# GRU step of a four-layer graph network: state parts and five groups of bias columns get semaphores of their own, compared with one value

### What is the reference?

```python
def step(h, pi):                       # 1250 times, H = 512
    ph = h @ W_hh.T + b_hh
    r = jax.nn.sigmoid(pi[:H] + ph[:H])
    z = jax.nn.sigmoid(pi[H:2 * H] + ph[H:2 * H])
    n = jnp.tanh(pi[2 * H:] + r * ph[2 * H:])
    h_new = (1.0 - z) * n + z * h
    return (h_new, h_new)
```

### What was edited?

The counters `gru_state0/1`, which went up twice a step, become `gru_high0/1` and `gru_low0/1`, which go up once. `gru_put0` (once a step, after columns r, z, n of half 0) becomes `gru_put_r0` and `gru_put_nz0`, and `gru_put1` (three times a step) becomes `gru_put_r1`, `gru_put_n1` and `gru_put_z1`. All waits of TensorE in a step then compare with t + 1. TensorE's first pairs of a step wait for column r alone; the wait for n and z follows four pairs later, and n goes ahead of z. VectorE forms t + 2 once at the head of a step for the two low parts. Outside the loop, semaphores of an earlier stage, once per execution, are merged into two counters (`plan`, `plan_turned`).

```diff
@@ gpsimd, in the loop
-                        pool.wait_ge(s(f"gru_state{c}"), 2 * t + 3)
+                        pool.wait_ge(s(f"gru_high{c}"), t + 2)
                         pool.wait_ge(s(f"gru_upd{c}"), t + 1)
@@ tensor, in the loop
-                    pe.wait_ge(s("gru_state0"), 2 * t + 1)
-                    pe.wait_ge(s("gru_put0"), t + 1)
-                    for g in range(3):
-                        gru_gate(u, 0, 0, g, part=1)
-                    pe.wait_ge(s("gru_state0"), 2 * t + 2)
+                    pe.wait_ge(s("gru_high0"), t + 1)
+                    pe.wait_ge(s("gru_put_r0"), t + 1)
+                    gru_gate(u, 0, 0, 0, part=1)
+                    pe.wait_ge(s("gru_put_nz0"), t + 1)
+                    gru_gate(u, 0, 0, 2, part=1)
+                    gru_gate(u, 0, 0, 1, part=1)
+                    pe.wait_ge(s("gru_low0"), t + 1)
                     for g in range(3):
                         gru_gate(u, 0, 0, g, part=0)
-                    pe.wait_ge(s("gru_put1"), 3 * t + 1)
+                    pe.wait_ge(s("gru_put_r1"), t + 1)
                     gru_gate(u, 1, 0, 0)
-                    pe.wait_ge(s("gru_put1"), 3 * t + 2)
+                    pe.wait_ge(s("gru_put_n1"), t + 1)
                     gru_gate(u, 1, 0, 2, every[:2])
-                    pe.wait_ge(s("gru_state1"), 2 * t + 1)
+                    pe.wait_ge(s("gru_high1"), t + 1)
                     for g in (0, 2):
                         gru_gate(u, 0, 1, g, part=1)
-                    pe.wait_ge(s("gru_state1"), 2 * t + 2)
+                    pe.wait_ge(s("gru_low1"), t + 1)
                     gru_gate(u, 0, 1, 0, part=0).then_inc(s("gru_r_mm0"), 1)
...
-                    pe.wait_ge(s("gru_put1"), 3 * t + 3)
+                    pe.wait_ge(s("gru_put_z1"), t + 1)
                     gru_gate(u, 1, 0, 1)
                     gru_gate(u, 1, 1, 1).then_inc(s("gru_z_mm1"), 1)
@@ scalar, in the loop
-                    put(t + 1, 0, 0)
+                    put(t + 1, 0, 0).then_inc(s("gru_put_r0"), 1)
                     gate_n(0)
                     gate_r(1)
                     put(t + 1, 0, 1)
-                    put(t + 1, 0, 2).then_inc(s("gru_put0"), 1)
-                    put(t + 1, 1, 0).then_inc(s("gru_put1"), 1)
+                    put(t + 1, 0, 2).then_inc(s("gru_put_nz0"), 1)
+                    put(t + 1, 1, 0).then_inc(s("gru_put_r1"), 1)
...
@@ vector
-            def low_part(t, u, c):
-
-                for last in ("upd", "state") if c == 0 else ("state", "upd"):
-                    dve.wait_ge(s(f"gru_{last}{c}"), t + 1 if last == "upd" else 2 * t + 3)
-                v.tensor_tensor(h16[:, 1 - u, c, 7:16:8], upd[:, 1 - u, c, 3:8:4], h16[:, 1 - u, c, 6:16:8], ALU.subtract).then_inc(s(f"gru_state{c}"), 1)
+            def low_part(t, made, u, c):
+
+                if c == 0:
+                    dve.wait_ge(s("gru_upd0"), t + 1)
+                    dve.wait_ge(s("gru_high0"), made)
+                else:
+                    dve.wait_ge(s("gru_high1"), made)
+                    dve.wait_ge(s("gru_upd1"), t + 1)
+                v.tensor_tensor(h16[:, 1 - u, c, 7:16:8], upd[:, 1 - u, c, 3:8:4], h16[:, 1 - u, c, 6:16:8], ALU.subtract).then_inc(s(f"gru_low{c}"), 1)
...
                     t = 2 * i + u
+                    made = nc.vector.compute_val(t + 2)
```

More of the change, by code:

```diff
@@ L245, in _ @@
             sp.dma_start(*w_rows(wslot(1), io["l1_W2"])).then_inc(s("l1w2_in"), 16)
-            for c in range(2):
-                sp.wait_ge(s(f"gru_put{c}"), (N + 1) * (1, 3)[c])
+            for columns in ("r0", "nz0", "r1", "n1", "z1"):
+                sp.wait_ge(s(f"gru_put_{columns}"), N + 1)
             sp.dma_start(l1_bias, io["l1_b1"].partition_broadcast(P)).then_inc(s("l1b1_in"), 16)
@@ L377, in _ @@
             pe.wait_ge(s("const"), 9)
-            pe.wait_ge(s("edges_f"), 1)
+            pe.wait_ge(s("plan"), 1)
             for a in range(3):
@@ L382, in _ @@
                     m = nc.tensor.transpose(psum[0:EP, a, h * EH:(h + 1) * EH], e_stage[0:EH, a, h], ident[0:EH, 0:EH])
-            m.then_inc(s("edges_turn"), 1)
-            pe.wait_ge(s("limits"), 1)
+            m.then_inc(s("plan_turned"), 1)
+            pe.wait_ge(s("plan"), 2)
             for a in range(2):
@@ L388, in _ @@
                        start=True, stop=True, skip_group_check=True)
-            m.then_inc(s("limits_all"), 1)
-            pe.wait_ge(s("span"), 1)
+            m.then_inc(s("plan_turned"), 1)
+            pe.wait_ge(s("plan"), 3)
             for a in range(2):
                 m = mm(psum[0:1, 4, a * NW:(a + 1) * NW], span[0:NW, a:a + 1], ident[0:NW, 0:NW], start=True, stop=True, skip_group_check=True)
-            m.then_inc(s("span_row"), 1)
-            pe.wait_ge(s("bounds"), 1)
+            m.then_inc(s("plan_turned"), 1)
+            pe.wait_ge(s("plan"), 4)
             def window(w, u):
@@ L528, in _ @@
                 pe.wait_ge(s(f"gru_kept{c}"), N + 2)
-                pe.wait_ge(s(f"gru_put{c}"), (N + 1) * (1, 3)[c])
+            for columns in ("r0", "nz0", "r1", "n1", "z1"):
+                pe.wait_ge(s(f"gru_put_{columns}"), N + 1)
             pe.wait_ge(s("wfc_in"), 16)
@@ L704, in put @@
                 return nc.scalar.copy(columns, big[:, bass.ds(t * 12 + c * 6 + 2 * g, 2)])
-            put(0, 0, 0)
+            put(0, 0, 0).then_inc(s("gru_put_r0"), 1)
             put(0, 0, 1)
-            put(0, 0, 2).then_inc(s("gru_put0"), 1)
+            put(0, 0, 2).then_inc(s("gru_put_nz0"), 1)
             for g in (0, 2, 1):
-                put(0, 1, g).then_inc(s("gru_put1"), 1)
+                put(0, 1, g).then_inc(s(f"gru_put_{'rzn'[g]}1"), 1)
             with act.Fori(0, N // 2) as i:
@@ L733, in _ @@
                     put(t + 1, 0, 1)
-                    put(t + 1, 0, 2).then_inc(s("gru_put0"), 1)
-                    put(t + 1, 1, 0).then_inc(s("gru_put1"), 1)
+                    put(t + 1, 0, 2).then_inc(s("gru_put_nz0"), 1)
+                    put(t + 1, 1, 0).then_inc(s("gru_put_r1"), 1)
                     gate_n(1)
                     gate_z(1)
-                    put(t + 1, 1, 2).then_inc(s("gru_put1"), 1)
-                    put(t + 1, 1, 1).then_inc(s("gru_put1"), 1)
+                    put(t + 1, 1, 2).then_inc(s("gru_put_n1"), 1)
+                    put(t + 1, 1, 1).then_inc(s("gru_put_z1"), 1)
             take_turned("fc", 0)
@@ L819, in _ @@
             link(v.tensor_copy(e_stage[0:EH, 0:2], e_int[0:EH]))
-            dve.sem_inc(s("edges_f"), 1)
+            dve.sem_inc(s("plan"), 1)
             pair_dst = e_stage[0:EH, 1].rearrange("p h e -> p (h e)")
@@ L823, in _ @@
             link(v.tensor_reduce(p_lim[:, 1:2], pair_dst, AX.X, ALU.max))
-            dve.sem_inc(s("limits"), 1)
-            dve.wait_ge(s("edges_turn"), 1)
+            dve.sem_inc(s("plan"), 1)
+            dve.wait_ge(s("plan_turned"), 1)
             link(v.tensor_copy(e_col[0:EP], psum[0:EP, 0:3, 0:ET]))
@@ L837, in _ @@
             dve.wait_ge(s("const"), 9)
-            dve.wait_ge(s("limits_all"), 1)
+            dve.wait_ge(s("plan_turned"), 2)
             link(v.tensor_scalar(hit[0:NW], psum[0:NW, 3, 0:EH], w_lim[0:NW, 1:2], None, ALU.is_lt))
@@ L843, in _ @@
                 link(v.tensor_reduce(span[0:NW, a:a + 1], hit[0:NW], AX.X, ALU.max))
-            dve.sem_inc(s("span"), 1)
-            dve.wait_ge(s("span_row"), 1)
+            dve.sem_inc(s("plan"), 1)
+            dve.wait_ge(s("plan_turned"), 3)
             last, first, count, total, before = (row[:, a] for a in range(5))
@@ L862, in _ @@
                 link(v.tensor_copy(bounds[:, a], val))
-            dve.sem_inc(s("bounds"), 1)
+            dve.sem_inc(s("plan"), 1)
             for h in range(2):
@@ L989, in _ @@
             for c in range(2):
-                dve.sem_inc(s(f"gru_state{c}"), 2)
+                dve.sem_inc(s(f"gru_high{c}"), 1)
+                dve.sem_inc(s(f"gru_low{c}"), 1)
                 dve.sem_inc(s(f"gru_fresh{c}"), 1)
@@ L1009, in high_part @@
             def high_part(u, c):
-                v.tensor_tensor_scan(h16[:, 1 - u, c, 0:16:2], upd_mul[:, c], upd_add[:, c], 0.0, ALU.mult, ALU.add).then_inc(s(f"gru_state{c}"), 1)
+                v.tensor_tensor_scan(h16[:, 1 - u, c, 0:16:2], upd_mul[:, c], upd_add[:, c], 0.0, ALU.mult, ALU.add).then_inc(s(f"gru_high{c}"), 1)
             def update(t, u, c):
@@ L1031, in _ @@
                     update(t, u, 0)
-                    low_part(t, u, 0)
+                    low_part(t, made, u, 0)
                     scan_n(t, 1)
@@ L1037, in _ @@
                     high_part(u, 1)
-                    low_part(t, u, 1)
+                    low_part(t, made, u, 1)
             for t in range(NT):
```

### What did one profiled run look like?

The page is one execution under the profiler, slowest core; times in us unless marked ns, Lnnn a source line. Parts: engine busy times, 40 slices in busy tenths (PEclk is TensorE's granted clock), DMA queues, the critical chain, the costliest instruction groups (busy, mean ns, idle before and its releaser), DMA issues.

```text
span 5168.6 us, 342011 instructions
## 1 busy us (share of the span) xinstructions
PE 5035.8 (97%) x131794; PEld 4272.7 (83%) x131795; DVE 2883.0 (56%) x16350; ACT 1951.4 (38%) x15372; POOL 842.8 (16%) x5071
## 2 busy tenths in 40 slices
PE   7899999999999999999999999999999999999989
PEld 7765579999999999999999999999999545555554
DVE  6551346666666666666666666666666534445551
ACT  0111025555555555555555555555555101221110
POOL 0000012222222222222222222222222000000000
PEclk9999999999999999999999999999999998999989
DMA  1012200000000000000000000000000100001011
GB/s 60 0 74 80 92 27 0 0 0 0 0 0 0 0 0 0 0 0 0 0 0 0 0 0 0 0 0 0 0 0 0 58 17 16 20 35 36 19 51 43
DMA packets 28932, 81.11 MB, mean 16 GB/s; under 512 B 1594, under 2 KB 1834, under 8 KB 28858
## 3 DMA queue, kind: packets, MB, share of 16 engines
q1 hardware_dynamic: 28858, 80.03, 4.2%
HBM read 58.08 MB, written 21.95 MB: 15 GB/s over the span
## 4 chain that ended last, share of the span: by engine, by line
PE 94%; DVE 2%; issue 2%; DVEq 1%; ACT 0%; POOL 0%; DMA 0%; ACTq 0%; SPq 0%; POOLq 0%
PE psum L494 64%; PE psum L564 8%; PE psum L363 5%; PE psum L353 4%; PE psum L576 4%; PE psum L411 3%; PE psum L476 2%; PE psum L550 2%; PE psum L640 1%; DVE r L877 1%; PE psum L426 0%; PE psum L458 0%; DVEq L872 0%; DVE r L876 0%; DVE stat L810 0%
## 5 line engine op out<-in xcount | busy, mean ns | idle before, releaser
L494 PE MATMUL psum<-h,r 128*128 128x16 f16 (+1 forms) x80000 | 3142.5, 181 | 8.8 <-ACT psum L704 4.4
L494 PEld LDWEIGHTS psum<-h,r 128*128 128x128 f16 x80000 | 2683.3, 96 | 94.9 <-ACT psum L704 5.0
L494 PE MATMUL psum<-h,hn 128*128 128x16 f16 (+1 forms) x40000 | 2133.0, 177 | 0.9 <-issue 0.9
L494 PEld LDWEIGHTS psum<-h,hn 128*128 128x128 f16 x40000 | 1593.9, 96 | 1.0 <-issue 1.0
L995 DVE TENSOR_TENSOR_SCAN psum<-mul_rz,psum 128x6 f32<-128x6 f32 x5000 | 851.7, 170 | 551.7 <-PE psum L494 502.2
L704 ACT COPY psum<-big 128x2 f32 (+1 forms) x7506 | 1003.5, 163 | 0.0
L315 POOL TENSOR_TENSOR upd_add<-upd,signs 128x4 f32<-128x4 f32 x2500 | 501.0, 200 | 2675.0 <-DVE upd L1014 1749.3
L717 ACT ACTIVATE mul_n<-psum 128x2 f32<-128x2 f32 x2500 | 433.1, 173 | 1135.4 <-DVE psum L995 1135.4
L726 ACT ACTIVATE upd_add<-psum 128x2 f32<-128x2 f32 x2500 | 433.0, 173 | 418.0 <-DVE psum L1001 418.0
L1014 DVE TENSOR_TENSOR_SCAN upd<-upd_mul,upd_add 128x8 f32<-128x8 f32 x2500 | 416.0, 166 | 300.4 <-ACT upd_mul L722 300.4
L1020 DVE TENSOR_TENSOR h<-upd,h 128x2 f16<-128x2 f32 x2500 | 423.4, 169 | 207.6
(11 more groups left out here) (224 smaller groups left out, 2536.5 us busy)
## 6 DMA issues: line engine op xcount, KB each, us to landing
ws<-in_Wl SPq DMA_DIRECT2D x9, 1024.0 KB, 5.3
ws<-in_Wr SPq DMA_DIRECT2D x9, 1024.0 KB, 7.5
edge_counts<-adj SPq DMA_DIRECT2D x2, 3051.8 KB
edge_weights<-big SPq DMA_DIRECT2D x1, 6103.5 KB
adj_rows<-big SPq DMA_DIRECT2D x1, 6103.5 KB
adj<-adj_rows SPq DMA_DIRECT2D x1, 6103.5 KB
big<-edge_counts SPq DMA_DIRECT2D x1, 6103.5 KB
adj<-edge_weights SPq DMA_DIRECT2D x1, 6103.5 KB
```

Of the source, the lines that this page charges most:

```text
L494: m = mm(places, whh16[g][:, part, 2 * kc + k, (2 * c + j) * P:(2 * c + j + 1) * P], state.unsqueeze(1).broadcast_to([P, COPIES, 2 - part] ...
```

### What were the times without the change?

| | before |
|---|---|
| time, median of 3 runs | 5169.01 us (5165.83 to 5171.61) |
| the profiled execution, its time | 5170.69 us |
| its span in the trace | 5168.6 us |
| TensorE matmuls (PE), busy | 5035.8 us (97%) |
| TensorE weight loads (PEld), busy | 4272.7 us (83%) |
| VectorE (DVE), busy | 2883.0 us (56%) |
| ScalarE (ACT), busy | 1951.4 us (38%) |
| GpSimd (POOL), busy | 842.8 us (16%) |
| share of the chain of waits at the matmuls of the GRU, line 494 | 64% |

### What happened to the run time?

New time over old: 0.9839, so faster.

| | before | after |
|---|---|---|
| time, median of 4 runs | 5167.42 us (5165.75 to 5171.61) | 5084.77 us (5079.43 to 5089.85) |
| ratio | | 0.9839, 95% interval [0.9822, 0.9856] |
| profiled execution: time, span | 5170.69 us, 5168.6 us | 5089.79 us, 5087.7 us |

The kernel is 1.6% faster, about 83 us. The first group shown here is the line of the GRU's weight loads in the kernel after. Against the earlier trace rows, the last load starts 80.1 us earlier (3950.5 against 4030.6) and the first 0.2 us earlier: of the 80.9 us between the two spans, 79.9 lie inside the 1,250 steps.

The account below looks back on a forecast made before the run. TensorE was taken to bound the stage: 2.665 us a step, 2.48 of it for 96 weight loads. From partly priced terms, not added up, it took 0.065 us a step, 80 us in all: 5089 us, between 5020 and 5170.

Parts of the forecast that it names:

- up to 0.07 us a step at the start of a step: Step head on TensorE: r pairs need only r columns, n and z asked four pairs later; up to 0.07 us per step.
- 0.03 to 0.09 us at the loop's return: Loop's return: fewer products of the step number are formed, priced at 0.03 to 0.09 us.
- a part of VectorE's without a price: VectorE's low part, starting 0.13 us after the update ended: a value made ahead shortens that, moving the step's next waits; unpriced.
- the forecast's own rival: Step head: the gap is only the issue of waits, so nothing changes; chance of the same time 0.13.
- loses more: Loop's return against the 0.12 us lost at a head: a whole 50 ns slice there starts one load, or none.
- The rival: Among r, n, z pairs: added wait and extra value cost TensorE 0.03 us more than freed, 5205 us; chance of slower 0.09.

### Why was the prediction right?

**The time.** 5089 us was forecast and 5084.8 measured: 0.065 us a step was taken, and the steps went from 2.665 to 2.601 us on average, 0.064. The stage is bound by TensorE's stream of 96 weight loads a step at 26 ns, 2.50 us, and the gain came out of the rest. That it came so close is in part luck. The prediction named up to 0.07 us a step at the start of a step, 0.03 to 0.09 us at the loop's return and a part of VectorE's without a price, and took 0.065 without adding them up. On average over the steps these measured 0.042 us at the start of a step (84 ns, in every second step alone), 0.015 at the loop's return (29 ns each time) and 0.007 at a later wait for the state.

**The main cause.** The loop runs two steps per iteration, so that every second step begins inside an iteration, the others at the loop's return. Of the 80 us that the steps gained, 62 lie in those that begin inside and 18 in those after the return. The 62 come from three waits of which each hides the others, and the whole gain takes all three changes: at the start of a step TensorE waited for one signal of the columns r, z and n and, nearly as long, for a register instruction behind the state's signal; with both gone, VectorE's low part of the state would have come too late but for its compare value, made ahead. With the first pairs of a step made to wait again for the signal of columns n and z, the kernel took 5140.2 us; with one register instruction put back between the wait for the state and the first pair, 5128.8; with VectorE forming its compare value between its waits again, 5149.8. Each undo alone gives back 44 to 65 us, and 44 + 55 + 65 = 164 us is twice the gain of 83. With any one of the three undone 18 to 39 us are left, much of it from the return. In turn the split of the columns alone, put into the old kernel, gained nothing: 5164.0 us, ratio 0.9992 [0.9983, 1.0002].

**The split columns.** The prediction said that asking for r alone at the head "uncovers up to 0.07 us per step". Where it was put is right, what it needs was incomplete. Before, inside an iteration, the state's signal came 13 ns after the last weight load of the old step had started, the columns' at 101, and the first load, which waited for the latter, at 143 (medians). But the register instruction that formed t + 1 stood between the state's wait and the load; with the split alone the load came at 130, only 14 ns earlier, and those 14 ns were lost again at the wait for half 1 of the state. So the forecast's own rival, that the gap is only the issue of waits and nothing changes, is near to what the split alone shows; the whole change escaped it because it took the register instruction away too. The prediction did name the end of the register work, but for the loop's return alone; it mattered more at the step that begins inside the iteration, where both together took the first load from 143 to 59 ns. At the return the split uncovers nothing: with the shared signal put back that step lasts 2645.0 ns, as after the change.

**The loop's return.** Priced at 0.03 to 0.09 us for fewer products of the step number, the step after the return became 0.029 us shorter (2674.4 to 2645.0 ns), the lower end of that. In the trace, TensorE's branch there takes 208 ns and begins 0.3 us ahead of the last weight load's start. After it, the instruction that sets the loop's registers begins 36 ns before that load, and the wait instruction, after the change, 102 ns after that, though the state's signal was there 49 ns earlier. That the return "loses more" than the start of a step inside an iteration was right, with 186 against 143 ns before the first load; the prediction read it from a number that counts the loads that ran in a 50 ns slice, not those that started. The first load after the return moved by more than the step, from 186 to 143 ns behind the one before it, but 14 ns of that are lost again in the two loads that follow. Of the 29 ns that stay, 15 are the register instruction, 44 ns long and no longer 59. The rest comes from returns that took 30 to 46 ns longer in two fifths of the old kernel's iterations (243 of 615; the middle one of all its gaps is 171 ns, the mean 186) and hardly vary after (142 to 144). In these returns the branch, or an instruction behind it, starts that much later. Why isn't settled: they occur as well, in a quarter of the iterations (154 of 615), with VectorE's value alone formed between its waits again, where TensorE's own program is that of the changed kernel.

**VectorE's value made ahead.** VectorE subtracts the low part of the state (what is left beside its fp16 high part) once the exact update is made. The prediction said that a value made ahead would move this low part earlier and "the next waits in the step move too", with no term of its own in the sum. It moved: the low part starts 23 ns after the update's signal, where it took 120 before. It is no side effect: with the value formed between the waits again, the low part starts 111 ns after that signal, and the kernel takes 65 us longer than after the change. TensorE, 84 ns earlier at the start of a step inside the iteration, then waits 57 ns at the low part of half 0 and, since the scan of n for half 1 stands behind the low part on VectorE, 42 ns more than after the change at the high part of half 1. That step lasts 2641.8 ns, nearly the 2646.7 of before.

**The other side.** The rival, that the added wait for n and z breaks TensorE's stream by 0.03 us a step more than is freed (over 1,250 steps that is 5206.5 us, put as 5205), did not come: the fifth load of a step, which carries the wait for n and z, follows at 26 ns, since that signal was there 55 ns ahead. The danger is real in another form: with the waits for r, for n and z and for the state all ahead of the first load, the kernel took 5223.8 us, 1.0115 [1.0099, 1.0132] of the old time, because the columns' wait moved from the load to an instruction in front of it.

### What carries over to other kernels?

Where a signal and a register operation end a wait within some 13 ns of each other (here the load at 143 ns by the one and at 130 by the other), removing one shows almost nothing; list from the trace when each of them is done, and the next engine's wait behind the head too, before pricing one. Form compare values ahead of the wait, or choose the counters so that one value serves a whole step, and let the signal that comes last be the one that the load itself waits for. Read the gain place by place in the step: a gap closed at the head can be lost 12 or 36 loads later.

### What did the runs show of the hardware?

- How soon a weight load starts after the signal depends on what carries the wait (medians over 615 steps that begin inside an iteration): 42 ns on the load itself (after the change, and with the shared signal), 104 ns on a semaphore instruction ahead of it (51 ns long; three waits at the first load), 112 ns on a register instruction ahead of it (32 ns long; one put back alone). The Trainium skill, "Perfetto Trace Analysis", Sequencer Loop, says that engine instructions are queued and wait there, while a control instruction is executed by the sequencer; by that a wait on a control instruction holds up the reading of what follows. The 42 against 104 and 112 ns agree.
- The Trainium skill, "Perfetto Trace Analysis", Identifying Dependency Chains, says that an instruction that waits for several engines can have semaphore instructions put ahead of it. The traces agree: in the changed kernel, in the one with the shared signal put back and in the one with three waits ahead of the first load, all but one of them stand on such an instruction (51 ns long). No register instruction stood between the waits there, and the wait left to the load was the first in the source.
- The loop's branch takes 208 ns on TensorE, 56 on VectorE and 45 on ScalarE and GpSimd (medians). The Trainium skill, "Advanced Engine Details and Errata", Control Flow Timing, has about 108 ns for a compare-and-branch; the measured 208 ns count here. What remains of the gap at the return, 143 ns every second step, is 73 us over the loop by its distance from the 26 ns spacing (117 x 625).
